# One activation table set in the attention steps, weight sums on ScalarE, chores reordered, a longer warm-up, and an interleaved contraction index

**Profile.** The page is one execution under the profiler, slowest core; times in us unless marked ns, Lnnn a source line. Parts: engine busy times, 40 slices in busy tenths (PEclk is TensorE's granted clock), DMA queues, the critical chain, the costliest instruction groups (busy, mean ns, idle before and its releaser), DMA issues.

```text
span 266.2 us, 3567 instructions; the slowest of 8 cores (261.1 to 266.2 us)
## 1 busy us (share of the span) xinstructions
PE 246.8 (93%) x1234; PEld 142.2 (53%) x1234; DVE 211.1 (79%) x300; ACT 132.4 (50%) x248; POOL 124.3 (47%) x112
## 2 busy tenths in 40 slices
PE   5898989999999799999999999999999988999890
PEld 5676777865444343444353434355446535388890
DVE  1157969486789996699999979988799595589675
ACT  0367877654536335343544533454554367563160
POOL 5036466523444513446943444955345484536130
PEclk9799999999999979999999999999999997999998
DMA  5991000150000020000000200000100000000001
GB/s 99 238 249 57 0 4 0 31 161 1 0 1 2 0 79 0 0 2 1 0 0 0 82 0 0 0 0 10 71 1 2 0 0 0 1 2 0 0 22 59
DMA packets 6209, 7.85 MB, mean 29 GB/s; under 512 B 704, under 2 KB 4688, under 8 KB 6192
## 3 DMA queue, kind: packets, MB, share of 16 engines
q1 hardware_dynamic: 5392, 7.03, 9.6%
q10 hardware_dynamic: 800, 0.59, 1.0%
HBM read 7.10 MB, written 0.52 MB: 29 GB/s over the span
## 4 chain that ended last, share of the span: by engine, by line
PE 76%; DVE 10%; DMA 4%; issue 4%; POOL 2%; ACT 2%; SPq 0%; ACTq 0%; POOLq 0%; DVEq 0%
PE ob L537 24%; PE trio L524 16%; PE trio L525 11%; PE sc L507 8%; DMA xT_sb<-in_xT 4%; PE trio L406 4%; PE ob L406 2%; DVE maxp L1243 2%; PE trio L547 2%; DVE q_low L1327 2%; DVE e_sb L1308 1%; POOL k_stack L1050 1%; PE sc L630 1%; DVE xT_sb L1290 1%; PE trio L489 1%
## 5 line engine op out<-in xcount | busy, mean ns | idle before, releaser
L878 ACT ACTIVATE probs<-trio 128x512 f32<-128x512 f32 x128 | 69.8, 596 | 83.9 <-PE trio L525 83.7
L331 POOL TENSOR_TENSOR acc<-acc,probs 128x512 f32<-128x512 f32 x56 | 74.4, 1329 | 74.0 <-ACT probs L878 73.9
L1243 DVE TENSOR_REDUCE maxp<-sc 128x2 f32<-128x1024 f32 x64 | 76.8, 1218 | 20.6 <-PE sc L508 20.1
L537 PE MATMUL ob<-probs,v_sb 128*64 128x512 f32 x256 | 69.4, 621 | 0.0
L331 DVE TENSOR_TENSOR acc<-acc,probs 128x512 f32<-128x512 f32 x56 | 54.7, 976 | 9.9 <-ACT probs L878 9.4
L524 PE MATMUL trio<-qa,kab 128*128 128x512 f32 x128 | 58.2, 455 | 2.1 <-ACT probs L878 2.1
L524 PEld LDWEIGHTS trio<-qa,kab 128*128 128x128 f32 x128 | 24.4, 191 | 56.6 <-ACT probs L878 38.2
L525 PE MATMUL trio<-qb,kab 128*128 128x512 f32 x128 | 51.6, 403 | 0.0
L507 PE MATMUL sc<-kab,qa 64*128 64x512 f32 x64 | 30.1, 488 | 0.5 <-DVE maxp L1243 0.5
L508 PE MATMUL sc<-kab,qa 64*128 64x512 f32 x64 | 30.0, 487 | 0.0
L525 PEld LDWEIGHTS trio<-qb,kab 128*128 128x128 f32 x128 | 24.7, 193 | 3.0
(11 more groups left out here) (192 smaller groups left out, 358.6 us busy)
## 6 DMA issues: line engine op xcount, KB each, us to landing
xT_sb<-in_xT SPq DMA_DIRECT2D x3, 512.0 KB, 13.0
w_nat<-in_w_fc SPq DMA_DIRECT2D x2, 512.0 KB, 4.2
w_nat<-in_w_proj SPq DMA_DIRECT2D x2, 512.0 KB, 3.7
xT_sb<-in_xT SPq DMA_DIRECT2D x2, 256.0 KB, 9.0
wqg_sb<-in_wq SPq DMA_DIRECT2D x2, 256.0 KB, 9.7
wqg_sb<-in_wq SPq DMA_DIRECT2D x1, 512.0 KB, 14.8
wo_sb<-in_wo SPq DMA_DIRECT2D x1, 512.0 KB, 14.8
xT_sb<-in_x SPq DMA_DIRECT2D x2, 256.0 KB, 2.8
```

Of the source, the lines that this page charges most:

```text
L331: eng.tensor_tensor(total, total, part, ALU.add).then_inc(summed, 1)
L537: mm = nc.tensor.matmul(ob[hd * D:(hd + 1) * D, :], v_sb[:, t, kv * D:(kv + 1) * D], probs[:, t % RING, hd * CHUNK:(hd + 1) * CHUNK], star ...
L878: nc.scalar.activation(probs[:, t % RING, hd * CHUNK:(hd + 1) * CHUNK], SCORE_BANKS[hd], ACT.Exp, scale=float(D) ** -0.5).then_inc(probs_r ...
L1243: nc.vector.tensor_reduce(maxp[:, u % 2, column:column + PASSES + 1:PASSES], MAX_PAIRS[j % 2], AX_X, ALU.max).then_inc(maxed, 1)
```

**Starting point.**

| | before |
|---|---|
| time, median of three runs | 269.09 us (268.6 to 269.16) |
| span of the profiled execution, slowest core | 266.2 us (cores from 261.1 us; its own time isn't on record) |
| busy: TensorE, VectorE, ScalarE, GpSimd | 246.8, 211.1, 132.4, 124.3 us |
| table loads of ScalarE | 4 of 1283 ns |
| TensorE's longest waits | 3.2 us for the key and value weights, 2.1 us for an exponential (L524 <- L878), 1.7 us ahead of L489 |
| first DMA on the chain that ended last | from 1.74 us, 11.86 us long, into the transposed activations |
| granted TensorE clock, mean of 8 to 14 us, 84 to 98 us, 219 to 234 us | 0.72, 0.88, 0.89 |

**Task.**

```python
# attention: B=2, S=2048, hidden 256, 8 query heads on 2 key heads, D=64
qg = hidden_states @ Wq                     # queries and gate
q, gate = qg[..., :H * D], qg[..., H * D:]
k, v = hidden_states @ Wk, hidden_states @ Wv
q, k = rope(q), rope(k)                     # first 16 of the 64 dimensions
attn = softmax(q k^T / sqrt(D))
x = layernorm(x + ((attn @ v) * silu(gate)) @ Wo)

# feed-forward: ternary weights of 256 -> 1024 -> 256, and a low-rank part
def bitlinear(x, w):                        # one scale for each row of w
    scale = clip(mean(abs(w), axis=1), 1e-5)
    return x @ (clip(round(w / scale), -1, 1) * scale).T
h = bitlinear(x, w_fc) + gate * (x @ v.T @ fast_b.T @ u.T)
r = max(h, 0)
x = layernorm(x + bitlinear(r * r, w_proj))
```

**Modification.** The tables of ScalarE are loaded by hand: a set with logarithm and exponential at the start, one with the square root after the last step. In the steps the inverse standard deviation is exp(-0.5 ln v), improved by one Newton step on VectorE, at step 11 of the last unit instead of a square root at step 10. The sums of absolute weights are made by ScalarE with an accumulating activation in four steps; VectorE's chores of the first unit move to other steps. The warm-up has 27 matmuls instead of 16. Where a contraction index of 256 was split as half times 128 over the partitions, a partition now takes two neighbouring rows.

```diff
-WARM_UP = 16
+WARM_UP = 27
+SUM_STEPS = [(0, 5), (1, 8), (2, 11), (3, 1)]
...
-        xT_v = xT.rearrange("(h p) t -> p h t", p=P)
-        wq_v = wq.rearrange("(h p) n -> p h n", p=P)
+        xT_v = xT.rearrange("(p h) t -> p h t", p=P)
+        wq_v = wq.rearrange("(p h) n -> p h n", p=P)
...
-            act.dma_start(wkv_sb[:, :, :], wkv.rearrange("(h p) n -> p h n", p=P)).then_inc(kv_loaded, 16)
+            act.dma_start(wkv_sb[:, :, :], wkv.rearrange("(p h) n -> p h n", p=P)).then_inc(kv_loaded, 16)
...
+            def weight_sums(k):
+                act.wait_ge(w_loaded, 16 * (k + 1))
+                if k < 2:
+                    for i in range(NAT_TILES):
+                        j = k * NAT_TILES + i
+                        last = nc.scalar.activation(magnitude[:, i * HID:(i + 1) * HID], wfc_nat[:, i, :], ACT.Abs,
+                                                    accum_out=scales[:, 0, j:j + 1])
+                else:
+                    j = JT + k - 2
+                    last = nc.scalar.activation(magnitude[:, :], w_nat[:, :], ACT.Abs, accum_out=scales[:, 0, j:j + 1])
+                last.then_inc(w_summed, 1)
...
+            def inverse_roots(k):
+                cols = slice(k * QT, (k + 1) * QT)
+                act.wait_ge(var_ready, (k + 1) * QT)
+                nc.scalar.activation(std[:, cols], var_eps[:, cols], ACT.Ln).then_inc(logs_done, 1)
+                act.wait_ge(logs_done, k + 1)
+                nc.scalar.activation(std[:, cols], std[:, cols], ACT.Exp, scale=-0.5).then_inc(std_done, QT)
...
+            nc.scalar.preload_act_table_set("natural_log_exp_and_others")
             round_part(("wkv",))
...
-                    if u == 0 and t == 9:
+                    if u == 0 and t == 8:
                         round_rank()
...
-                    if u == 3 and t == 10:
-                        deviations(0)
+                    if (u, t) in SUM_STEPS:
+                        weight_sums(SUM_STEPS.index((u, t)))
+                    if u == 3 and t == 11:
+                        inverse_roots(0)
...
-            nc.scalar.activation(root_of_one[:, :], ones[:, 0:1], ACT.Sqrt)
+            nc.scalar.preload_act_table_set("sqrt_and_others")
...
-            def thresholds(cols, w, count):
-                link(nc.vector.tensor_reduce(full[:, cols], w, AX_X, ALU.add, apply_absolute_value=True))
+            def thresholds(cols, count):
                 link(nc.vector.tensor_scalar(full[:, cols], full[:, cols], 1.0 / count, 1e-5, ALU.mult, ALU.max))
...
             def wfc_thresholds(a):
-                dve.wait_ge(w_loaded, 16 * (a + 1))
-                thresholds(slice(a * NAT_TILES, (a + 1) * NAT_TILES), wfc_nat, HID)
+                dve.wait_ge(w_summed, a + 1)
+                thresholds(slice(a * NAT_TILES, (a + 1) * NAT_TILES), HID)
...
             def first_norms(f):
+                cols = slice(f * QT, (f + 1) * QT)
+                dve.wait_ge(std_done, (f + 1) * QT)
+                link(nc.vector.tensor_tensor(rstd[:, cols], std[:, cols], std[:, cols], ALU.mult))
+                link(nc.vector.tensor_tensor(rstd[:, cols], rstd[:, cols], var_eps[:, cols], ALU.mult))
+                link(nc.vector.tensor_scalar(rstd[:, cols], rstd[:, cols], -0.5, 1.5, ALU.mult, ALU.add))
+                link(nc.vector.tensor_tensor(rstd[:, cols], rstd[:, cols], std[:, cols], ALU.mult))
                 for i in range(QT):
-                    normalise(f, i, y1[f], x1[f], x1_done)
+                    s = f * QT + i
+                    nc.vector.tensor_scalar(x1[f][:, i, :], y1[f][:, i, :], mv[:, s, 0:1], rstd[:, s:s + 1],
+                                            ALU.subtract, ALU.mult).then_inc(x1_done, 1)
...
-            chores = {(0, 5): lambda: wfc_thresholds(0), (0, 8): lambda: wfc_below(0), (0, 10): lambda: rank_low(),
-                      (0, 11): lambda: wfc_above(0),
+            chores = {(0, 6): lambda: wfc_thresholds(0), (0, 7): lambda: wfc_below(0), (0, 9): lambda: rank_low(),
+                      (0, 14): lambda: wfc_above(0),
```

More of the change, by code:

```diff
@@ L199, in layer_kernel @@
         rstd = sb("rstd", [P, NORMS * QT])
-        root_of_one = sb("root_of_one", [P, 1])
         scales = sb("scales", [P, 3, JT + HC])
+        magnitude = sb("magnitude", [P, FFN])
         def split_parts(item):
@@ L280, in layer_kernel @@
         rank_cleared, rank_rounded, rank_split = sem("rank_cleared"), sem("rank_rounded"), sem("rank_split")
-        w_loaded, w_used = sem("w_loaded"), sem("w_used")
+        w_loaded, w_used, w_summed = sem("w_loaded"), sem("w_used"), sem("w_summed")
         xres_loaded = [sem(f"xres_loaded{i}") for i in range(HALVES)]
@@ L309, in layer_kernel @@
         sq_split_pool = sem("sq_split_pool")
-        post_done = sem("post_done")
+        post_done, logs_done = sem("post_done"), sem("logs_done")
         dve_chain = sem("dve_chain")
@@ L1219, in wp_thresholds @@
             def wp_thresholds(h):
-                dve.wait_ge(w_loaded, 16 * (h + 3))
-                thresholds(slice(JT + h, JT + h + 1), w_nat[:, :], FFN)
+                dve.wait_ge(w_summed, h + 3)
+                thresholds(slice(JT + h, JT + h + 1), FFN)
             def wp_below(h):
```

**Predicted.** TensorE was taken to set the pace from mid-kernel, about 2.57 us a step, with gains where it waits. Terms -2.9 - 2.2 + 0.8 - 0.3 = -4.6 us gave 264.5 us, range 262.3 to 266.8 us.

**After the run.** The kernel now needs 2.6% less time.

The change makes the kernel faster by more than I forecast: 261.85 us against 268.9 us (medians of six runs each, on one chip), a ratio of 0.9744 with a 95% interval of 0.9701 to 0.9786. One of the six executions after (276.4 us), and all but one in a second timing of the whole change, ran slow with cores at a lower clock, and the ratios leave such executions out.

What follows compares the result with a forecast made beforehand.

Steps and rivals of the forecast that it cites:

- table loads at step 10 of the last unit: ScalarE's square-root and exponential table loads around the second variance make TensorE wait; both go, taken as 2.6 us less.
- half clock behind them: Last unit, after step 10: TensorE's clock no longer sinks behind the wait, about 0.3 us less.
- wait at step 13 of the first unit: TensorE stands 1.7 us until VectorE has placed the row maxima; the wait should go, 2.2 us less with slow matmuls.
- half clock behind it: First unit, after step 13: 0.7 us of slow matmuls go with the wait, inside the 2.2 us.
- sums on ScalarE: Four 128x256 passes overrun a step's spare time by 0.3 to 0.6 us, twice; two 128x1024 passes fit; charged 0.8 us.
- front: Before the steps: first activations' second half still lands at 13.6 us, interleaving moves the same bytes; 0.3 us less allowed.
- The clock: Slow matmuls behind the two waits go: about 0.3 us in the last unit, 0.7 us in the first.
- a pass of 1.66 us: VectorE's threshold pass near step 13 of the first unit, claimed to move behind the placing of the row maxima.

**Why the prediction was right on the side and wrong on the size and on one cause.**

The main cause is two waits of TensorE inside the attention steps that went away, and with them the half clock behind each. From the slowest core's span the change took 7.23 us: 3.38 us at step 13 of the first unit and 3.27 us between steps 10 and 15 of the last. Two parts of the change do this: logarithm and exponential from one table set, and the weight chores of the first unit at other steps. With these two alone, on another chip, the kernel ran at 0.9793 of the time before, against 0.9744 for the whole change.

The terms of the forecast, and what the spans of the slowest cores give (the wait and the clock behind it are told apart by the cores before whose clock stayed full):

| term | forecast | measured |
|---|---|---|
| table loads at step 10 of the last unit | -2.6 us | -1.85 us |
| half clock behind them | -0.3 us | -1.42 us |
| wait at step 13 of the first unit | -1.5 us | -1.89 us |
| half clock behind it | -0.7 us | -1.37 us |
| sums on ScalarE | +0.8 us | 0 |
| front | -0.3 us | -0.64 us |
| the rest | 0 | -0.06 us |
| sum | -4.6 us | -7.23 us |

- **The clock: the term that was mis-sized most.** I charged 1.0 us for slow matmuls behind the two waits, and on the slowest core they cost 2.8 us, 1.4 us behind either wait (16.4 less 15.0, and 11.7 less 10.3). Every core had both waits; in the profiled execution before, three cores fell to half clock at step 13 and two behind the loads. The time is that of the slowest core, core 5, which fell at both: that makes 7.2 us of a gain that is 5.1 us in the median of the cores (262.8 to 257.7 us). The Trainium skill, "TensorE: Matmul & The Clock Gate", section "What's actually happening", says that a clock gate sets the rate by how busy the array was of late, and that activity releases it; the traces agree, in that each fall in the steps stands behind a wait of TensorE and none is left in the steps of the changed kernel.
- **The table loads at step 10: right in mechanism, 0.75 us too high.** I took 2.6 us, since the step behind the wait was a little shorter than usual. The exponentials of step 11 came 3.2 us earlier (2.44 in place of 5.66 us), but before, on a core at full clock, the next two steps took 1.96 and 1.92 us, where they take 2.44 and 2.81 us in the changed kernel: 1.4 us of the wait had been caught up. That the whole step-10 forecast of 2.9 us came near the 3.27 us measured is luck, as the loads were taken too high and their clock too low. With the square roots put back alone both prices returned, the wait on all eight cores and the half clock on six. The Trainium skill, "ScalarE activation tables: per-element evaluation and per-set limits", section "What a function is on this engine", states that functions of different sets lie one load of 1283 ns apart and that functions of one set need none; the traces agree, with loads of 1283 ns before and none in the steps after.
- **The wait at step 13: right in the place, wrong in the reason.** I said that VectorE had no idle time there, that one sum of 1.2 us less would therefore bring the row maxima forward, and that a pass of 1.66 us would move behind them. The step that failed is that the sum's 1.2 us reach the maxima. VectorE was busy from the comparisons on, but it idled between the sum and them, 0.75 us ahead of the last reduction before the comparisons. With the sums put back on VectorE no wait returned (8.28 to 8.30 us from step 13 to the next unit); with the chores put back to their old steps the whole wait of 1.7 us returned, with the sums still on ScalarE, and the saved time had become idle time: the comparisons started 23.97 us behind the first exponentials, against 23.98 us before. And the pass of 1.66 us stood behind the maxima before the change too, as its start at 92.96 us against 91.11 us showed. What helped is that the comparisons and the low-rank parts moved one step up, into the idle time. So the placing of the maxima starts 0.73 us earlier (34.14 us behind the first exponentials in place of 34.87), and it no longer begins 0.03 us behind the start of an addition of GpSimd and takes 0.24 us in place of 1.33. Of this second gain of 1.1 us the forecast had nothing.
- **The sums on ScalarE: a charge of 0.8 us that did not fall due.** Four accumulating passes start 0.40 us apart (69.60, 70.00, 70.40 and 70.80 us), with the read-out of 198 ns hidden under the next pass, and the exponentials behind them start at 71.20 us, on the old rhythm: steps 0 to 6 take 15.6 us with and without them. They cost nothing. The 0.12 us that the changed kernel loses ahead of step 13 belong to the new steps of the chores, since that stretch takes 34.3 us there with the sums on either engine and 34.15 us with the old steps; the table takes them off the gain at that wait. The sums bring nothing inside the steps either: at the new steps the work saved on VectorE lets the comparisons start 2.3 us earlier, and they and the next two additions then take 2.3 us longer.
- **The front: forecast at -0.3 us, -0.64 us between the two slowest cores, and not shown to be the change's.** With the old warm-up and the old loads the kernel still ran at 0.9816 of the time before, and the start of the first exponentials differs more between executions of one front than between the fronts.

**What to carry to other kernels.**

Taking work off an engine helps a wait behind it only as far as the time reaches that wait. Here 1.2 us less work on VectorE was worth none: with the old order idle time took it up, and with the new order operations that ran longer did. Look for the last idle time ahead of the wait and move chores into it, and look at what the operation that ends the wait will run beside; the two together were worth the whole wait of 1.7 us. Price a wait of TensorE with the clock that it costs, and by the slowest of the cores, since each core falls or doesn't by itself. Keep functions of ScalarE that alternate inside a loop in one table set: two loads and a wait for data between them had stretched one step by 3.2 us.

**What the runs showed of the hardware that I had not expected.**

- The placing of the maxima, two VectorE operations of 128x4, took 0.24 us in the changed kernel and 1.32 us with the chores at their old steps, where it began 0.03 us behind the start of an addition of GpSimd; the two ended at 91.84 us, the addition at 91.75 us. So a chore moved by a step can gain or lose a microsecond by what GpSimd happens to do. The Trainium skill, "SBUF — State Buffer", section "Who interferes with whom", names a port pair that the two engines share, and lock for a whole instruction; the durations fit that.
- VectorE's additions of 128x512 took 0.68 us or up to 1.5 us in the same way: two that began 0.3 us behind an addition of GpSimd in the changed kernel took 1.52 and 1.51 us and ended 0.55 us behind its end, and one that began after GpSimd's had ended, with the sums back on VectorE, took 0.68 us.
- A wait of 1.7 us was enough to send the clock to half on five of eight cores with the chores at the old steps, and one of 2.1 us on six of eight with the square roots put back; the others waited as long and kept it. In the kernel before it was three and two of eight.
- With the square roots put back, the exponentials started at once after the second table load: the load ended at 216.04 us (214.76 and 1.28) and they began at 216.05 us.
